# Linear attention with a mixture-of-experts layer on eight cores: accumulations begun by their own first matmul, tile 0's numerators ahead of the chunk states, and paced weight loads

## The chip, the cores and the metric

One Trainium2 chip, eight of its cores, one program on all of them with different data and no traffic between them. The metric is the device time in microseconds (us) of the slowest core. Engines are named TensorE (PE in the profile), VectorE (DVE), ScalarE (ACT), GpSimd (POOL) and SyncE (SP), the last of which only issues transfers here.

## The reference, cut to what matters

`x` is 4 sequences of 512 tokens with 128 features. First a linear attention of 16 heads of 8 features, in chunks with a running state; then a residual and a layer norm; then a feed-forward layer of 64 experts of width 88 and a shared one of width 176, weighted by a router; then a residual and a layer norm.

```python
q = (elu(q) + 1) * scale;  k = elu(k) + 1
attn = einsum('bhld,bhmd->bhlm', qi, ki) * causal
num  = einsum('bhlm,bhme->bhle', attn, vi) + einsum('bhld,bhde->bhle', qi, S)
den  = attn.sum(-1) + einsum('bhld,bhd->bhl', qi, Z)
S, Z = S + einsum('bhmd,bhme->bhde', ki, vi), Z + ki.sum(2)
x = layernorm(x + (num / den) @ W_out.T)
scores = sigmoid(x @ gate_w.T)        # group top 2 sums, best 4 groups of 8, top 8 experts
rw = 2.5 * scores / sum of the chosen scores, zero elsewhere
x = layernorm(x + sum over experts of rw * mlp(x) + mlp_shared(x))
```

## The kernel before, in words

A core owns 256 tokens (two tiles of 128) of one sequence and reads the up to 256 tokens ahead of them as `in_b`; it works out its own starting state. The own tokens are taken as four chunks of 64 (`CHUNKS`), the heads as four quads (`QUADS`). Each engine's instructions stand in one stream written out by hand, in `build`; semaphores with a wait for a count order the streams.

**Attention (TensorE lines 595 to 701).** After the projections, line 620 multiplies the zero tile `idle` into the whole of bank 1 with `start=True`, so that what follows in this bank (the denominators `denb` and the output `yb[0]`) can be added with `start=False`. Line 624 forms the centred output weights in `kwb`, the `scores` are 64 small matmuls (line 634), line 644 forms the state of the tokens ahead (`st0`), and line 649 transposes the keys of three chunks beside the centred weights in bank 0, which ScalarE copies to `kw` in one instruction (line 312, `s_kt` to `s_kw`). VectorE makes half of the allowed attention (line 422), the product for the denominators (`prod`, line 429) and the masked starting state (`sm0`, line 432).

Then, in this order, TensorE runs: `residual(0)` (line 665); the denominators (line 677, after `s_prod`); `carried` of both tiles with `sm0` (line 661), which begins the numerators `numt`; the chunk states (line 685, eight fp32 passes, after `s_kw`) and `residual(1)`, which releases VectorE's `sma` (line 435); `attended(0)` (line 656, 32 small matmuls that add values to `numt[0]`); `carried(0)` with `sma`, whose end releases `divide(0)` (line 442, `s_num`); `attended(1)` and two `carried` of tile 1; `output(0)` and `output(1)` (line 669, each after its own `divide`); and the first four matmuls of the narrow feed-forward units 0 and 1 (`narrow`, line 708) between the two `variance` (line 673). VectorE does `divide(0)`, `divide(1)`, `unscaled(0)`, `unscaled(1)` (`yt`, line 447), then `normalise` (lines 451 and 452) and `tokens_lower` (`x1l`, line 458). An fp32 matmul runs as two passes and is two instructions in the profile.

**Router (VectorE lines 492 to 542).** A chain on VectorE alone: `sfc` (line 494, from ScalarE's `th`), 16 searches for maxima (line 499), the group choice, `masked` (line 516), `choice` (line 522), the top 8, the weights `rwd`. The products of units 0 to 3 (line 473) stand between its links. TensorE transposes `rwd` (line 792) between the gate matmuls of unit 7 and its up matmuls, and everything that follows needs what it returns.

**Feed-forward (TensorE lines 734 to 817).** The 23 weight units (384 KB each) are loaded by SyncE at line 207, one transfer a unit, all issued one after the other from the landing of `in_a` on, into a place of their own each (`raw`). From unit 2 on a unit's gate and up weights are split into an upper part `wh` and a lower part `wl`, and each of the products is three fp32r matmuls (lines 741, 742, 745). GpSimd copies the upper parts of the units in `POOL_UPPER` (line 269) and subtracts for the lower parts of all (line 276); ScalarE copies the other upper parts (line 345, `split`), each between two `silu` (line 351). `gate(7)` waits until the lower part of unit 7 is there; `up(u)` waits for an earlier unit's product, because three banks are shared in turn.

Of the kernel before, what the change touches and what calls it, by code (L numbers as in the profile page):

```python
# [10 lines left out]
P = 128  # L11
OWN = BATCH * SEQ // CORES
TILES = OWN // P
# [26 lines left out]
FUTURE = -1.0e30  # L40

NARROW = 2
POOL_UPPER = (2, 3, 4, 5, 6)
EARLY = 8
W_SLOTS, H_SLOTS, SIL_SLOTS, U_BANKS = 8, 12, 4, 3
LAST = UNITS - 1

A_X = 0
A_WQ = A_X + OWN
# [15 lines left out]
MADE = {name: n + 1 for n, name in enumerate(("zero", "ident", "twice", "future", "twiceb", "futureb", "centre",  # L65
                                             "below", "bown", "seen"))}
SET = {name: n + 1 for n, name in enumerate(("ones", "vx", "mean"))}


def build(nc, a_in, b_in, router_in, w_units, out):  # L70
# [8 lines left out]
    with ctx:  # L79
# [10 lines left out]
        x_own = [in_a[:, A_X + P * t:A_X + P * t + P] for t in range(TILES)]  # L90
# [109 lines left out]
        @block.sync  # L200
        def _(sp):
            sp.dma_start(in_a[:, :], a_in).then_inc(s_in_a, 16)
            sp.dma_start(in_b[:, :], b_in).then_inc(s_in_b, 16)
            sp.dma_start(in_router[:, :], router_in).then_inc(s_in_router, 16)
            sp.wait_ge(s_in_a, 16)
            for u in range(UNITS):
                sp.dma_start(raw[:, u, :], w_units[u]).then_inc(s_raw[u], 16)
            sp.wait_ge(s_yo, 1)
            sp.dma_start(out[:, 0, :], yo[:, 0, :]).then_inc(s_out, 16)
            sp.wait_ge(s_out, 16 * TILES)  # L210

        @block.gpsimd
        def _(pool):
# [53 lines left out]
            def upper_weights(u):  # L267
                pool.wait_ge(s_raw[u], 16)
                G.tensor_copy(wh[:, u % W_SLOTS, :], raw[:, u, 0:GU]).then_inc(s_whp, 1)  # L269

            def lower_weights(u):
                if u in POOL_UPPER:
                    pool.wait_ge(s_whp, 1 + POOL_UPPER.index(u))
                else:
                    pool.wait_ge(s_wh, u - POOL_UPPER[-1])
                G.tensor_tensor(wl[:, u % W_SLOTS, :], raw[:, u, 0:GU], wh[:, u % W_SLOTS, :].bitcast(f32),  # L276
                                ALU.subtract).then_inc(s_wl, 1)

            for u in POOL_UPPER:
                upper_weights(u)  # L280
                lower_weights(u)
            for u in range(POOL_UPPER[-1] + 1, UNITS):
                lower_weights(u)
# [2 lines left out]
        def _(act):  # L286
# [54 lines left out]
            def split(u):  # L341
                act.wait_ge(s_raw[u], 16)
                if u >= NARROW + W_SLOTS:
                    act.wait_ge(s_u, u + 1 - W_SLOTS)
                S.activation(wh[:, u % W_SLOTS, :], raw[:, u, 0:GU], ACT.Copy).then_inc(s_wh, 1)  # L345
# [6 lines left out]

            silu(0)
            silu(1)
            split(7)
            silu(2)
            split(8)
            silu(3)
            split(9)
            silu(4)  # L360
            split(10)
            silu(5)
            silu(6)
            act.wait_ge(s_rtt, 1)
# [226 lines left out]
        def _(pe):  # L591
# [23 lines left out]
            for c in range(CHUNKS):  # L615
                last = mm(vdb[:, E * c:E * c + E], xd[:, c].rearrange("p n k -> p (n k)"), wv, start=True, stop=True, skip_group_check=True)
            last.then_inc(s_vd_p, 1)
            pe.wait_ge(s_idle, 1)
            pe.wait_ge(s_fq, 1)
            mm(bank[:, 1, :].rearrange("p (k c) -> p k c", k=4), idle[:, :],  # L620
               idle[:, :].unsqueeze(1).to_broadcast([P, 4, P]), start=True, stop=False, skip_group_check=True)
            pe.wait_ge(s_fk, 1)
            pe.wait_ge(s_made, MADE["centre"])
            mm(kwb[:, 0:P], wo, centre[:, :], start=True, stop=True, skip_group_check=True)

            pe.wait_ge(s_qxv, 1)
            pe.wait_ge(s_qxa, 2)
            pe.wait_ge(s_qxp, 1)
# [17 lines left out]
            last.then_inc(s_st, 1)  # L646
            pe.wait_ge(s_fkd, 1)
            for c in range(CHUNKS - 1):
                last = transpose(kwb[:, P + P * c:2 * P + P * c], fkd[:, c].rearrange("p n k -> p (n k)"), ident[:, :])
            last.then_inc(s_kt, 1)  # L650

            def attended(t):
                for c in (2 * t, 2 * t + 1):
                    for r in range(PAIRS):
                        for g in range(QUADS):
                            mm(numt[t][QW * g:QW * g + QW, HALF * (c % 2):HALF * (c % 2) + HALF], vx[:, c, g, r, :],
                               att[:, g, c, r, :], start=False, stop=False, skip_group_check=True)

            def carried(t, state, first, start=False):
                lo = P * t + HALF * first  # L660
                return mm(numt[t][:, HALF * first:P], state, fq[:, lo:P * t + P], start=start, stop=not start,  # L661
                          skip_group_check=True)

            def residual(t):
                return mm(yb[t], centre[:, :], x_own[t], start=(t == 1), stop=False, skip_group_check=True)

            def output(t):
                pe.wait_ge(s_ao, t + 1)
                mm(yb[t], woc, aot[:, t, :], start=False, stop=True, skip_group_check=True).then_inc(s_y, 1)

            def variance(t):
                pe.wait_ge(s_sq, t + 1)
                mm(varb[t], mean[:, :], sq[:, t, :], start=True, stop=True, skip_group_check=True).then_inc(s_var, 1)

            residual(0)
            pe.wait_ge(s_prod, 1)
            mm(denb, bown[:, :], prod[:, :], start=False, stop=True, skip_group_check=True).then_inc(s_den, 1)
            pe.wait_ge(s_sm0, 1)
            pe.wait_ge(s_vd, 1)
            for t in range(TILES):  # L680
                carried(t, sm0[:, :], 0, True)
            pe.wait_ge(s_kw, 1)
            for n, chunks in ((0, (0,)), (1, (0, 1)), (2, (2,))):
                for c in chunks:
                    mm(partb[:, P * n:P * n + P], kw[:, 1 + c, :], vd[:, c, :], start=(c == chunks[0]),  # L685
                       stop=(c == chunks[-1]), skip_group_check=True)
            residual(1).then_inc(s_states, 1)
            pe.wait_ge(s_vx, 2)
            pe.wait_ge(s_att_a, 1)
            pe.wait_ge(s_att_v, 1)  # L690
            attended(0)
            pe.wait_ge(s_sma, 1)
            carried(0, sma[:, 0, :], 1).then_inc(s_num, 1)
            pe.wait_ge(s_att_a, 2)
            pe.wait_ge(s_att_v, 2)
            attended(1)
            carried(1, sma[:, 1, :], 0)
            carried(1, sma[:, 2, :], 1).then_inc(s_num, 1)
            pe.wait_ge(s_set, SET["mean"])
            output(0)  # L700
            output(1)

            def narrow(u, t, part, tokens):

                dst = (ubank(u) if part else gbank(u))
                for c in range(CPU):
                    col = P * (CPU * part + c)
                    last = mm(dst[:, OWN * c + P * t:OWN * c + P * t + P], raw[:, u, col:col + P],  # L708
                              tokens[:, P * t:P * t + P], start=True, stop=True, skip_group_check=True)
                return last  # L710

            pe.wait_ge(s_yt, 1)
            pe.wait_ge(s_raw[0], 16)
            narrow(0, 0, 1, yt)
            variance(0)
            pe.wait_ge(s_yt, 2)
            narrow(0, 1, 1, yt).then_inc(s_u, 1)
# [158 lines left out]
```

## Time and profile before

| what | us |
|---|---|
| the three timed runs | 80.88, 81.56, 81.85 |
| their median | 81.56 |
| the profiled execution's own time | 81.52 |
| its span on the slowest core (core 1) | 80.0 |
| spans of the eight cores | 78.0 to 80.0 |
| busy on core 1: TensorE, VectorE, GpSimd, ScalarE | 72.2, 49.8, 35.7, 34.3 |

The span runs from a core's first instruction to its last; the time of an execution is that of the slowest core and holds some 1.5 us around its span. TensorE matmuls overlap in their last part, so the distance from one start to the next says more than a duration. "idle before <-" names what ended a wait.

### The profile page before, as it was taken

Reading aid. Unit: us, or ns where it says so; the run is one execution under the profiler, and the core shown is the slowest. Engines: PE = TensorE matmul, PEld = TensorE weight load, DVE = VectorE, ACT = ScalarE, POOL = GpSimd, SP = SyncE. Lnnn points to the kernel's source line nnn. Section 1 sums busy time; section 2 is a strip of 40 time slices with the busy share of each in tenths; the row PEclk is TensorE's granted clock in tenths of the full one; section 3 lists DMA queues with packets and bytes.
Section 4 is the critical chain, followed back from the end, with each engine's and each line's share of the span. In section 5 each row is a group of like instructions: output and inputs, shape, how many; then the busy total and the mean of one; then the engine's idle time right before and its main releaser. Section 6 shows DMA issues by size and latency. Waiting matters only on the chain.

```text
span 80.0 us, 2065 instructions; the slowest of 8 cores (78.0 to 80.0 us)
## 1 busy us (share of the span) xinstructions
PE 72.2 (90%) x676; PEld 67.4 (84%) x676; DVE 49.8 (62%) x121; ACT 34.3 (43%) x67; POOL 35.7 (45%) x45
## 2 busy tenths in 40 slices
PE   4999989889988798899999999999999999999900
PEld 1279878779978697799999999999999999999900
DVE  3428892234898997999996163556655655663170
ACT  4116573048894712770505325533355222119040
POOL 4924638999949830296062360566544400000000
PEclk9999999999999999999999999999999999999999
DMA  0859989999999999940000000000000000000002
GB/s 0 244 88 267 286 244 258 319 337 321 347 333 332 308 341 304 344 168 16 0 0 0 0 8 0 4 0 0 0 0 0 8 0 0 0 0 0 0 8 66
DMA packets 4042, 9.90 MB, mean 124 GB/s; under 512 B 448, under 2 KB 832, under 8 KB 4032
## 3 DMA queue, kind: packets, MB, share of 16 engines
q1 hardware_dynamic: 3888, 9.70, 39.1%
q8 instruction: 6, 0.10, 0.5%
q10 hardware_dynamic: 144, 0.07, 0.3%
q14 instruction: 4, 0.03, 0.2%
HBM read 9.64 MB, written 0.13 MB: 122 GB/s over the span
## 4 chain that ended last, share of the span: by engine, by line
PE 69%; DVE 15%; issue 8%; ACT 3%; DVEq 1%; ACTq 0%
PE bank L772 25%; PE bank L741 10%; PE bank L742 9%; PE bank L745 9%; PE bank L708 4%; PE bank L597 2%; PE bank L601 2%; PE bank L661 2%; DVE sfc L494 2%; DVE gsort L499 1%; DVE hid L473 1%; DVE choice L522 1%; PE bank L685 1%; PE bank L606 1%; DVE yo L582 1%
## 5 line engine op out<-in xcount | busy, mean ns | idle before, releaser
L276 POOL TENSOR_TENSOR wl<-raw,wh 128x512 fp32r<-128x512 f32 x21 | 26.7, 1280 | 21.0 <-ACT wh L345 20.3
L741 PE MATMUL bank<-x1h,wh 128*128 128x256 f32 x84 | 25.4, 303 | 1.6 <-DVE hid L473 1.6
L351 ACT ACTIVATE sil<-bank 128x512 f32<-128x512 f32 x23 | 13.6, 597 | 27.6 <-PE bank L745 27.5
L742 PE MATMUL bank<-x1h,wl 128*128 128x256 f32 x84 | 23.8, 284 | 0.0
L745 PE MATMUL bank<-x1l,wh 128*128 128x256 f32 x84 | 23.8, 284 | 0.0
L772 PE MATMUL bank<-raw,hid 128*128 128x128 f32 x184 | 23.1, 275 | 0.0
L772 PEld LDWEIGHTS bank<-raw,hid 128*128 128x128 f32 x184 | 21.9, 192 | 0.2 <-issue 0.2
L741 PEld LDWEIGHTS bank<-x1h,wh 128*128 128x128 f32 x84 | 16.0, 190 | 2.1 <-issue 2.1
L475 DVE TENSOR_TENSOR bank<-bank,sil 128x512 f32<-128x512 f32 x14 | 9.8, 698 | 10.9 <-ACT sil L351 10.9
L745 PEld LDWEIGHTS bank<-x1l,wh 128*128 128x128 f32 x84 | 15.9, 190 | 0.0
L742 PEld LDWEIGHTS bank<-x1h,wl 128*128 128x128 f32 x84 | 15.9, 190 | 0.0
L483 DVE TENSOR_TENSOR hid<-bank,rt 128x512 f32<-128x512 f32 x14 | 9.7, 691 | 2.0 <-PE bank L772 1.7
L345 ACT ACTIVATE wh<-raw 128x512 fp32r<-128x512 f32 x16 | 10.0, 625 | 0.0
L473 DVE TENSOR_TENSOR hid<-bank,sil 128x512 f32<-128x512 f32 x8 | 5.3, 680 | 0.0
L483 DVE TENSOR_TENSOR hid<-hid,bank 128x512 f32<-128x512 f32 x8 | 5.0, 681 | 0.2 <-DVE bank L547 0.2
L269 POOL CAST wh<-raw 128x512 fp32r<-128x512 f32 x5 | 3.1, 623 | 1.4 <-DMA raw<-w_units 1.4
L597 PE MATMUL bank<-const-bfloat16-1.0 128*128 128x512 bf16 x4 | 1.9, 619 | 1.1 <-PEq L868 1.1
L322 ACT ACTIVATE sq<-yt 128x128 f32<-128x128 f32 x2 | 0.6, 310 | 4.2 <-DVE yt L447 4.2
L708 PE MATMUL bank<-yt,raw 128*128 128x128 f32 x16 | 2.4, 281 | 0.0
L708 PE MATMUL bank<-x1t,raw 128*128 128x128 f32 x16 | 2.2, 282 | 0.0
L246 POOL TENSOR_SCALAR qx<-fq,in_a 128x256 f32<-128x256 f32 x1 | 0.9, 927 | 2.6 <-DVE fq L393 2.6
L708 PEld LDWEIGHTS bank<-yt,raw 128*128 128x128 f32 x16 | 2.0, 191 | 0.0
(128 smaller groups left out, 74.6 us busy)
## 6 DMA issues: line engine op xcount, KB each, us to landing
raw<-w_units SPq DMA_DIRECT2D x23, 384.0 KB, 13.1
in_a<-a_in SPq DMA_DIRECT2D x1, 259.0 KB, 2.9
in_b<-b_in SPq DMA_DIRECT2D x1, 256.0 KB, 3.2
in_router<-router_in SPq DMA_DIRECT2D x1, 64.0 KB, 3.8
out<-yo SPq DMA_DIRECT2D x1, 64.0 KB, 1.7
out<-yo ACTq DMA_DIRECT2D x1, 64.0 KB, 1.6
```

The costliest lines, as they stand in the source:

```text
L276: G.tensor_tensor(wl[:, u % W_SLOTS, :], raw[:, u, 0:GU], wh[:, u % W_SLOTS, :].bitcast(f32), ALU.subtract).then_inc(s_wl, 1)
L345: S.activation(wh[:, u % W_SLOTS, :], raw[:, u, 0:GU], ACT.Copy).then_inc(s_wh, 1)
L351: S.activation(sil[:, u % SIL_SLOTS, :], gbank(u), ACT.Silu).then_inc(s_sil, 1)
L473: V.tensor_tensor(slot(u), ubank(u), sil[:, u % SIL_SLOTS, :], ALU.mult).then_inc(s_p, 1)
L475: V.tensor_tensor(ubank(u), ubank(u), sil[:, u % SIL_SLOTS, :], ALU.mult).then_inc(s_p, 1)
L483: V.tensor_tensor(slot(u).rearrange("p (c t) -> p c t", c=CPU), src, weights, ALU.mult)\
L597: mm(bank[:, 6, :], one.to_broadcast([P, P]), one.to_broadcast([P, 4 * P]), start=True, stop=True, skip_group_check=True)
L708: last = mm(dst[:, OWN * c + P * t:OWN * c + P * t + P], raw[:, u, col:col + P], tokens[:, P * t:P * t + P], start=True, stop=True, skip_g ...
L741: mm(own, big, x1h[:, :], start=True, stop=False, skip_group_check=True)
L742: mm(own, small, x1h[:, :], start=False, stop=False, skip_group_check=True)
L745: last = mm(own, big, x1l[:, :], start=False, stop=True, skip_group_check=True)
L772: last = mm(outb[t], slot(u)[:, OWN * c + P * t:OWN * c + P * t + P], raw[:, u, GU + P * c:GU + P * c + P], start=False, stop=stop and c = ...
```

## The change

- SyncE: the transfers of units 3 to 7 each wait until the unit three before has landed (`IN_FLIGHT`, `PACED`); units 8 to 22 follow in the same queue.
- GpSimd copies the upper part of unit 7 too (`POOL_UPPER`), and waits between the copy and the subtraction of unit 6 until VectorE has finished both `x1l` (`s_x1l`).
- ScalarE: without `split(7)`; `split(8)`, `(9)`, `(10)` stand one place earlier each, ahead of `silu(2)`, `silu(3)` and `silu(4)`.
- TensorE: the zero matmul over bank 1 is gone; `denb` and `yb[0]` begin with `start=True`. A zero matmul of 128 columns begins `numt[0]` instead. The centred output weights are formed behind the key transposes and release `s_kt`. `attended(0)` runs ahead of the chunk states; the denominators, `residual(0)` and the two `carried` with `sm0` come after them, and both `carried` with `sma` only after `attended(1)`. The wait for `mean` stands ahead of the first `variance`.

```diff
--- before.py
+++ after.py
@@ -40,10 +40,11 @@
 FUTURE = -1.0e30
 
 NARROW = 2
-POOL_UPPER = (2, 3, 4, 5, 6)
+POOL_UPPER = (2, 3, 4, 5, 6, 7)
 EARLY = 8
 W_SLOTS, H_SLOTS, SIL_SLOTS, U_BANKS = 8, 12, 4, 3
 LAST = UNITS - 1
+IN_FLIGHT, PACED = 3, 8
 
 A_X = 0
 A_WQ = A_X + OWN
@@ -204,6 +205,8 @@
             sp.dma_start(in_router[:, :], router_in).then_inc(s_in_router, 16)
             sp.wait_ge(s_in_a, 16)
             for u in range(UNITS):
+                if IN_FLIGHT <= u < PACED:
+                    sp.wait_ge(s_raw[u - IN_FLIGHT], 16)
                 sp.dma_start(raw[:, u, :], w_units[u]).then_inc(s_raw[u], 16)
             sp.wait_ge(s_yo, 1)
             sp.dma_start(out[:, 0, :], yo[:, 0, :]).then_inc(s_out, 16)
@@ -278,6 +281,8 @@
 
             for u in POOL_UPPER:
                 upper_weights(u)
+                if u == POOL_UPPER[-2]:
+                    pool.wait_ge(s_x1l, TILES)
                 lower_weights(u)
             for u in range(POOL_UPPER[-1] + 1, UNITS):
                 lower_weights(u)
@@ -352,13 +357,12 @@
 
             silu(0)
             silu(1)
-            split(7)
+            split(8)
             silu(2)
-            split(8)
+            split(9)
             silu(3)
-            split(9)
+            split(10)
             silu(4)
-            split(10)
             silu(5)
             silu(6)
             act.wait_ge(s_rtt, 1)
@@ -615,14 +619,7 @@
             for c in range(CHUNKS):
                 last = mm(vdb[:, E * c:E * c + E], xd[:, c].rearrange("p n k -> p (n k)"), wv, start=True, stop=True, skip_group_check=True)
             last.then_inc(s_vd_p, 1)
-            pe.wait_ge(s_idle, 1)
-            pe.wait_ge(s_fq, 1)
-            mm(bank[:, 1, :].rearrange("p (k c) -> p k c", k=4), idle[:, :],
-               idle[:, :].unsqueeze(1).to_broadcast([P, 4, P]), start=True, stop=False, skip_group_check=True)
             pe.wait_ge(s_fk, 1)
-            pe.wait_ge(s_made, MADE["centre"])
-            mm(kwb[:, 0:P], wo, centre[:, :], start=True, stop=True, skip_group_check=True)
-
             pe.wait_ge(s_qxv, 1)
             pe.wait_ge(s_qxa, 2)
             pe.wait_ge(s_qxp, 1)
@@ -646,8 +643,9 @@
             last.then_inc(s_st, 1)
             pe.wait_ge(s_fkd, 1)
             for c in range(CHUNKS - 1):
-                last = transpose(kwb[:, P + P * c:2 * P + P * c], fkd[:, c].rearrange("p n k -> p (n k)"), ident[:, :])
-            last.then_inc(s_kt, 1)
+                transpose(kwb[:, P + P * c:2 * P + P * c], fkd[:, c].rearrange("p n k -> p (n k)"), ident[:, :])
+            pe.wait_ge(s_made, MADE["centre"])
+            mm(kwb[:, 0:P], wo, centre[:, :], start=True, stop=True, skip_group_check=True).then_inc(s_kt, 1)
 
             def attended(t):
                 for c in (2 * t, 2 * t + 1):
@@ -662,7 +660,7 @@
                           skip_group_check=True)
 
             def residual(t):
-                return mm(yb[t], centre[:, :], x_own[t], start=(t == 1), stop=False, skip_group_check=True)
+                return mm(yb[t], centre[:, :], x_own[t], start=True, stop=False, skip_group_check=True)
 
             def output(t):
                 pe.wait_ge(s_ao, t + 1)
@@ -672,33 +670,33 @@
                 pe.wait_ge(s_sq, t + 1)
                 mm(varb[t], mean[:, :], sq[:, t, :], start=True, stop=True, skip_group_check=True).then_inc(s_var, 1)
 
-            residual(0)
-            pe.wait_ge(s_prod, 1)
-            mm(denb, bown[:, :], prod[:, :], start=False, stop=True, skip_group_check=True).then_inc(s_den, 1)
-            pe.wait_ge(s_sm0, 1)
+            pe.wait_ge(s_idle, 1)
             pe.wait_ge(s_vd, 1)
-            for t in range(TILES):
-                carried(t, sm0[:, :], 0, True)
+            mm(numt[0], idle[:, :], idle[:, :], start=True, stop=False, skip_group_check=True)
+            pe.wait_ge(s_vx, 2)
+            pe.wait_ge(s_att_a, 1)
+            pe.wait_ge(s_att_v, 1)
+            attended(0)
             pe.wait_ge(s_kw, 1)
             for n, chunks in ((0, (0,)), (1, (0, 1)), (2, (2,))):
                 for c in chunks:
                     mm(partb[:, P * n:P * n + P], kw[:, 1 + c, :], vd[:, c, :], start=(c == chunks[0]),
                        stop=(c == chunks[-1]), skip_group_check=True)
             residual(1).then_inc(s_states, 1)
-            pe.wait_ge(s_vx, 2)
-            pe.wait_ge(s_att_a, 1)
-            pe.wait_ge(s_att_v, 1)
-            attended(0)
-            pe.wait_ge(s_sma, 1)
-            carried(0, sma[:, 0, :], 1).then_inc(s_num, 1)
+            pe.wait_ge(s_prod, 1)
+            mm(denb, bown[:, :], prod[:, :], start=True, stop=True, skip_group_check=True)
+            residual(0).then_inc(s_den, 1)
+            pe.wait_ge(s_sm0, 1)
+            carried(0, sm0[:, :], 0)
+            carried(1, sm0[:, :], 0, True)
             pe.wait_ge(s_att_a, 2)
             pe.wait_ge(s_att_v, 2)
             attended(1)
+            pe.wait_ge(s_sma, 1)
+            carried(0, sma[:, 0, :], 1).then_inc(s_num, 1)
             carried(1, sma[:, 1, :], 0)
             carried(1, sma[:, 2, :], 1).then_inc(s_num, 1)
-            pe.wait_ge(s_set, SET["mean"])
             output(0)
-            output(1)
 
             def narrow(u, t, part, tokens):
 
@@ -709,9 +707,11 @@
                               tokens[:, P * t:P * t + P], start=True, stop=True, skip_group_check=True)
                 return last
 
+            output(1)
             pe.wait_ge(s_yt, 1)
             pe.wait_ge(s_raw[0], 16)
             narrow(0, 0, 1, yt)
+            pe.wait_ge(s_set, SET["mean"])
             variance(0)
             pe.wait_ge(s_yt, 2)
             narrow(0, 1, 1, yt).then_inc(s_u, 1)
```

## Rows read from the trace of the kernel before

**Rows 1.** Spans and mean granted TensorE clock of each core (0 and 1).

```profile
core 0: 78.5 us, clock 1.000
core 1: 80.0 us, clock 1.000
```

**Rows 2.** Windows, core 1: busy time of PE, PEld, DVE, ACT, POOL; clock, DMA.

```profile
48.00:60.00 12.00, 12.00 (x105) 12.00 (x104) 6.73 (x10) 5.58 (x10) 5.95 (x5) 1.00 0.00 1
```

**Rows 3.** Timeline, TensorE of core 1: start us, us, engine, line, operation, count, idle.

```profile
7.91 0.38 PE L620 MATMUL bank<-idle 128*128 128x512 bf16 x1
...
8.55 1.20 PE L634 MATMUL bank<-qx,fk 32*64 32x128 f32 x64
...
11.22 0.67 PE L677 MATMUL bank<-prod,bown 128*128 128x256 f32 x2 [0.28 <-DVE prod L429]
...
12.17 1.06 PE L685 MATMUL bank<-vd,kw 128*128 128x128 f32 x8
...
13.38 0.65 PE L656 MATMUL bank<-att,vx 128*32 128x64 f32 x32
14.26 0.41 PE L661 MATMUL bank<-fq,sma 128*128 128x64 f32 x2 [0.23 <-DVE sma L435]
...
15.18 0.66 PE L661 MATMUL bank<-fq,sma 128*128 128x128 f32 x4
15.68 0.44 PE L669 MATMUL bank<-aot,kw 128*128 128x128 f32 x2
16.46 0.46 PE L669 MATMUL bank<-aot,kw 128*128 128x128 f32 x2 [0.34 <-DVE aot L442]
16.77 0.68 PE L708 MATMUL bank<-yt,raw 128*128 128x128 f32 x4
```

**Rows 4.** Timeline, VectorE of core 1, attention.

```profile
9.96 0.66 DVE L422 TENSOR_SCALAR att<-bank 128x512 f32<-128x512 f32 x1
...
13.56 0.56 DVE L435 TENSOR_TENSOR sma<-bank,bown 128x384 f32<-128x384 f32 x1 [1.62 <-PE bank L665]
14.85 0.29 DVE L442 SCALAR_TENSOR_TENSOR aot<-rd,bank 128x128 f32<-128x128 f32 x1 [0.73 <-PE bank L661]
...
16.23 0.29 DVE L447 COPY yt<-bank 128x128 f32<-128x128 f32 x1
17.02 0.29 DVE L447 COPY yt<-bank 128x128 f32<-128x128 f32 x1 [0.51 <-PE bank L669]
```

**Rows 5.** Timeline, ScalarE of core 1: the copy of keys and centred weights.

```profile
10.82 0.60 ACT L312 ACTIVATE kw<-bank 128x512 f32<-128x512 f32 x1 [0.38 <-PE bank L649]
```

**Rows 6.** Timeline, VectorE of core 1, router.

```profile
19.99 0.93 DVE L458 TENSOR_TENSOR x1l<-x1t,x1h 128x128 fp32r<-128x128 f32 x2
...
21.15 1.21 DVE L494 SCALAR_TENSOR_TENSOR sfc<-th,biasp 128x128 f32<-128x128 f32 x1 [0.23 <-ACT th L337]
...
26.03 1.26 DVE L516 SCALAR_TENSOR_TENSOR masked<-gleft,sfc 128x128 f32<-128x128 f32 x1
...
27.82 1.00 DVE L522 TENSOR_SCALAR choice<-masked 128x128 f32<-128x128 f32 x1
```

**Rows 7.** Timeline, GpSimd of core 1: first copy (unit 2), unit 6, units 7 to 9.

```profile
12.22 0.61 POOL L269 CAST wh<-raw 128x512 fp32r<-128x512 f32 x1 [1.39 <-DMA raw<-w_units]
...
20.92 1.28 POOL L276 TENSOR_TENSOR wl<-raw,wh 128x512 fp32r<-128x512 f32 x1
23.36 3.78 POOL L276 TENSOR_TENSOR wl<-raw,wh 128x512 fp32r<-128x512 f32 x3 [1.16 <-ACT wh L345]
```

**Rows 8.** Timeline, VectorE of core 0, router.

```profile
20.32 1.28 DVE L458 TENSOR_TENSOR x1l<-x1t,x1h 128x128 fp32r<-128x128 f32 x2
21.52 0.28 DVE L494 SCALAR_TENSOR_TENSOR sfc<-th,biasp 128x128 f32<-128x128 f32 x1
...
26.91 0.71 DVE L522 TENSOR_SCALAR choice<-masked 128x128 f32<-128x128 f32 x1
```

**Rows 9.** Timeline, GpSimd of core 0: subtraction of unit 6.

```profile
19.98 1.27 POOL L276 TENSOR_TENSOR wl<-raw,wh 128x512 fp32r<-128x512 f32 x1
```

**Rows 10.** One line's view, L207 on core 1: issue to landing of 23 units.

```profile
DMA to landing us min/median/max: 4.7/13.1/16.6
```

## The prediction

> **What bounds the kernel now.** I first read the list of cores [rows 1]: core 1 needs 80.0 us, core 0 has the same work and the same clock and needs 78.5, and all eight cores lie between 78.0 and 80.0. The granted clock is full on both, so it explains nothing. The windows come next: from 48 to 60 us TensorE is busy 12.00 of 12.00 us [rows 2], and so it is nearly everywhere behind the router. The end of the run is therefore the moment at which the router's answer reaches TensorE plus a fixed stretch of matmuls. What is left to win lies ahead of that: the attention, and the router chain on VectorE, on which TensorE waits in several short pieces.
>
> The router chain shows why core 1 is the slowest. Its `choice` (line 522) ends at 27.82 + 1.00 = 28.82 us [rows 6], on core 0 at 26.91 + 0.71 = 27.62 [rows 8]. These 1.20 us make most of the 1.5 us between the spans, although core 0 began `x1l` 0.33 us later (20.32 against 19.99). The durations tell where the time goes. `sfc`, an operation on two tiles in SBUF, takes 1.21 us on core 1 and 0.28 us on core 0. On core 1 it lies over GpSimd's subtraction of unit 6, which ends at 20.92 + 1.28 = 22.20 [rows 7], and `sfc` ends at 22.36, 0.16 us behind it. On core 0 the same subtraction runs from 19.98 to 21.25 [rows 9] and meets `x1l` instead, which takes 1.28 us for two. `masked` behaves likewise: the three subtractions that begin at 23.36 end at 27.14, and `masked` ends at 26.03 + 1.26 = 27.29, 0.15 behind them; `choice` is held in the same way by the next one. So GpSimd's phase against VectorE's chain sets when the router is done.
>
> **Part 1, TensorE up to the outputs, on core 1.** The zero matmul over bank 1 and the centred weights stand between 7.91 and 8.55 us [rows 3], 0.64 us for both. Both leave the place ahead of the scores. The scores need VectorE's and GpSimd's `qx`, so I give core 1 only 0.1 us of it (0 to 0.64 are the ends). Cores whose `in_b` lands late have TensorE itself as the limit there; core 0 ran 0.33 us behind core 1 at `x1l` and should catch up with it.
>
> - `kw` (ScalarE) begins at 10.82 [rows 5]. It now waits for the centred weights too, two passes of about 0.12 us, less the 0.1 gained: 10.94, end 11.54. The step to TensorE is 0.14 us (`sma` ends at 13.56 + 0.56 = 14.12, its reader starts at 14.26 [rows 3, 4]), so the chunk states can begin at 11.68.
> - `attended(0)` needs `att`, which ends at 9.96 + 0.66 = 10.62 [rows 4]. It begins at about 10.8, behind the new zero matmul (a quarter of the old one's columns, 0.1 us), and takes 0.58 to 0.65 us [rows 3]: it fits ahead of 11.68 and costs nothing. If `att` or the values came 0.3 us later, it would cost what it exceeds.
> - Chunk states and `residual(1)` take 13.38 - 12.17 = 1.21 us, to 12.89. `sma` begins 13.56 - 12.17 = 1.39 us after the chunk states' start: 13.07 to 13.63. Denominators and two `carried` take 12.17 - 11.22 = 0.95, `residual(0)` 0.24: 14.08. `attended(1)`, 0.60: 14.68. By then `sma` has long been there, so the wait of 0.23 us ahead of 14.26 is gone.
> - `carried(0)` at 14.68 releases `divide(0)` 14.85 - 14.26 = 0.59 us later: 15.27. It now stands behind `attended(1)` too. `output(0)` can start at 15.27 + 0.29 + 0.14 = 15.70, where it was 15.68. The old order had tile 0 early and tile 1 late; the new has both together. `carried(1)` at 14.80 releases `output(1)` 16.46 - 15.18 = 1.28 us later: 16.08, 0.38 earlier.
> - `unscaled(0)` starts 17.02 - 16.46 = 0.56 us behind `output(0)`: 16.26 (16.23 before [rows 4]), and the first narrow matmul 0.29 + 0.14 later, at 16.69 against 16.77. Behind it TensorE is in order as before.
>
> So the reordering gives `output(1)` 0.4 us and leaves the rest of the chain 0.08 us, because the next matmul reads tile 0. I take 0.1 us on core 1 and 0.43 on a core like core 0; the ends are -0.2 (`kw` later than worked out, all in line behind it) and 0.5. The denominators and `residual(0)` end at about 12.89 + 0.5 + 0.24 = 13.63, and the inverse behind them is two ScalarE operations of half the size of `kw` (0.60 us [rows 5]): with two steps at most 1.48 us, 15.11, ahead of `divide(0)` at 15.27. Here `x1l` begins at 19.89 us on both cores. The waits moved to `mean` and the earlier `split(8)` to `(10)` cost nothing: `mean` was made at the start.
>
> **Part 2, GpSimd and the router.** With the new wait GpSimd stands still while VectorE makes `x1l`. I find no row of `x1l` without a subtraction or copy over it; `yt` of the same size takes 0.29 us [rows 4], so two take 0.58 (the ends are 0.45 and the 0.93 of rows 6). With the step of 0.14 us the subtraction of unit 6 begins at W = 19.89 + 0.58 + 0.14 = 20.61 us. `sfc` is ready at 21.15 - 0.10 = 21.05 and is held until W + 1.28 + 0.16 = 22.05 us. Before it ended at 22.36 on core 1, but at 21.80 on core 0: the wait takes the collision from `x1l` and gives it to `sfc`, on every core.
>
> Then GpSimd goes on without a pause, since it copies unit 7 itself. From the first copy at 12.22 to the subtraction at 20.92 [rows 7] are 8.70 us, four subtractions of 1.26 and five stretches for a copy and its gaps, so 0.73 each. Subtractions then end at W + 1.28 (unit 6), + 3.27 (7), + 4.53 (8), + 5.79 (9) and + 7.05 (10). `masked` was ready 26.03 - 22.36 = 3.67 us after the end of `sfc`, so at W + 5.11. It falls into unit 9 and ends at W + 5.94. `choice` begins 27.82 - 27.29 = 0.53 later, falls into unit 10 and ends at about W + 7.15 = 27.76 us.
>
> Against 28.82 on core 1 that is 1.06 us earlier; against 27.62 on core 0 it is 0.14 later. Of the 1.06, 0.1 is part 1, some 0.2 the shorter `sfc`, and the rest is that units 7 to 10 no longer begin at 23.36 behind ScalarE's copy of unit 7.
>
> A rule of the Trainium skill bears on this (SBUF — State Buffer, section "Who interferes with whom"): a VectorE instruction with two SBUF inputs and a GpSimd instruction that reads SBUF exclude each other, and whichever starts first holds the shared ports for its whole length. By that rule nothing is slowed in proportion: each of the four VectorE operations ends just behind a subtraction, and the trace agrees with 0.16 and 0.15 us. By it the new wait is a poor shield, for it lets the subtraction start 0.4 us before `sfc`. It is the mechanism from which the sum above goes, and the sum stands on the rows alone.
>
> **Part 3, the paced transfers.** Unit 2 landed at 12.2 us on core 1, for which GpSimd waited 1.39 us [rows 7]. With three in flight units 0 to 2 share the queues with nothing behind them; I take unit 2 at 11 to 12.2. That lets GpSimd finish unit 5 and the copy of unit 6 by 18.9 to 20.7, mostly ahead of W. If only at 20.7, W is 20.9 and 0.3 us is lost. The later units are not on the path: ScalarE reads unit u + 5 only behind the `silu` of unit u.
>
> **The sum.** Core 1: 80.0 - 1.06 = 78.94. Core 0: 78.5 + 0.14 = 78.64. The execution's time stood 81.52 - 80.0 = 1.52 us over the span: 80.46. I add nothing to speak of for a core that is late for another reason and forecast 80.5 us. The profiled execution (81.52) and the median (81.56) agree, so no correction is made. Its own range is 80.0 to 81.1.
>
> **Rivals.**
> - *The slowest core was never bound by this phase.* The run ends with the slowest of eight, and a landing or a stall somewhere in the attention may delay one core in each execution by 0.5 to 0.8 us whatever the order. For it speaks that the timed runs of before spread by 1 us; against it that core 1's excess is accounted for by rows 6 and 7. It gives 78.6 + 0.7 + 1.5 = 80.8 to 81.4 us; I say 81.2.
> - *Slower: pacing starves the splitting.* With three in flight a unit lands every L/3, L being the time from issue to landing. With 4.7 us, the least seen [rows 10], unit 7 lands at 12.2 + 5 x 4.7 / 3 = 20.0, in time for GpSimd's copy at W + 1.28 = 21.9. The rest of rows 10 is time in a queue, which is short now. It decides from L = 5.8 us on. With 7 us unit 7 lands at 23.9, GpSimd stands 2.0 us, and ScalarE stands in `split(8)` with `silu(2)` behind it, on which VectorE's products and TensorE's banks wait: 80.5 + 2.0 = 82.5 us. Against it: 4.7 us was measured with two other inputs in the queues.
> - *The change does more than I count:* part 1 gains its 0.4 us whole, if TensorE finds the second tile's data early enough to close up later, and `sfc` gets in ahead of the subtraction (GpSimd slow to wake). Then `sfc` ends 0.7 us earlier and `masked` may fall one subtraction earlier: 79.6 us.
>
> **How the numbers follow.** Forecast 0.48, unbound core 0.30, slower 0.11, more 0.11. A measurement of this kernel tells about 1% from no change, so faster means under 80.74 and slower over 82.38. Of the forecast's 0.48, 0.36 lies under 80.74, with 0.11 of the last and 0.03 of the first rival: 0.50. Slower has the 0.08 of the pacing case that reach so far. The remaining 0.42 is no change to tell. The range runs from 79.6 to 81.8 us: it takes in the first rival and leaves out most of the slow one and the edge of the fast one.
>
> **What would show it.** In the profile after: the scores no later than now and TensorE without a wait ahead of the carried states; `output(0)` waiting for `divide(0)`, the two outputs some 0.4 us apart, the first narrow matmul less than 0.5 us earlier on core 1; `x1l` near 0.6 us for two on every core; the subtraction of unit 6 at its end, and `sfc` held to about 1 us on every core; five subtractions at the distances above, `choice` ending near 27.8 us on most cores, and spans closer together than 78.0 to 80.0. I am wrong if `sfc` shows 0.28 us, if ScalarE or GpSimd waits on a transfer past 20 us, if `attended(0)` delays the chunk states, or if the slowest core is late for a reason ahead of `x1l`.

## The result and the profile after

| | before | after |
|---|---|---|
| median of 20 runs each, us | 81.56 | 81.07 |
| ratio, 95% interval | | 0.9954 (0.9932 to 0.9976) |
| profiled execution: its time and slowest span, us | 81.52, 80.0 | 81.08, 79.3 |
| spans of the eight cores, us | 78.0 to 80.0 | 78.8 to 79.3 |

In this comparison the kernel after is 0.5 us faster by the medians and 0.5% by the ratio. I had forecast 80.5 us, 1.1 us or 1.3% less, so the measured gain is between a third and a half of the forecast one. The ratios compare only executions close to each kernel's fastest, which in the experiments leaves out many executions of the kernel before with one late core, the very thing at stake here, so I give the medians over all runs too.

The list of cores after the change (three of eight) shows them close together, as forecast; but all are longer than core 0 was in [rows 1]:

```profile
core 0: 79.0 us, clock 0.994
core 1: 78.9 us, clock 0.989
...
core 7: 79.3 us, clock 0.995
```

Core 7 is now the slowest. Its windows answer to [rows 2]: TensorE is as full as before behind the router.

```profile
48.00:60.00 12.00, 12.00 (x105) 12.00 (x104) 6.96 (x10) 5.91 (x11) 6.46 (x5) 1.00 0.01 2
```

The timeline of TensorE on core 7 answers to [rows 3]:

```profile
8.61 1.20 PE L631 MATMUL bank<-qx,fk 32*64 32x128 f32 x64
...
10.69 0.39 PE L648 MATMUL bank<-centre,in_b 128*128 128x128 f32 x2
10.92 0.22 PE L675 MATMUL bank<-idle 128*128 128x128 bf16 x1
11.07 0.65 PE L654 MATMUL bank<-att,vx 128*32 128x64 f32 x32
11.92 1.13 PE L683 MATMUL bank<-vd,kw 128*128 128x128 f32 x8 [0.20 <-ACT kw L317]
...
14.89 0.88 PE L659 MATMUL bank<-fq,sma 128*128 128x64 f32 x6
15.94 0.91 PE L667 MATMUL bank<-aot,kw 128*128 128x128 f32 x4 [0.17 <-DVE aot L446]
17.09 0.57 PE L706 MATMUL bank<-yt,raw 128*128 128x128 f32 x3 [0.25 <-DVE yt L451]
```

Three short waits stand in these rows, as before, but at other places: for `kw` ahead of the chunk states, for `divide(0)` ahead of the outputs, for `yt` ahead of the first narrow matmul. The narrow matmul starts at 17.09 us, on core 1 before it was 16.77. VectorE and ScalarE of the same core, answering to [rows 4, 5]:

```profile
15.51 0.29 DVE L446 SCALAR_TENSOR_TENSOR aot<-rd,bank 128x128 f32<-128x128 f32 x1 [1.57 <-PE bank L659]
15.95 0.29 DVE L446 SCALAR_TENSOR_TENSOR aot<-rd,bank 128x128 f32<-128x128 f32 x1 [0.16 <-PE bank L659]
16.51 0.29 DVE L451 COPY yt<-bank 128x128 f32<-128x128 f32 x1 [0.27 <-PE bank L667]
```

```profile
11.18 0.60 ACT L317 ACTIVATE kw<-bank 128x512 f32<-128x512 f32 x1 [0.68 <-PE bank L648]
```

The router on VectorE and the subtractions on GpSimd of core 7, answering to [rows 6 to 9]:

```profile
20.29 0.48 DVE L462 TENSOR_TENSOR x1l<-x1t,x1h 128x128 fp32r<-128x128 f32 x2
21.48 0.93 DVE L498 SCALAR_TENSOR_TENSOR sfc<-th,biasp 128x128 f32<-128x128 f32 x1 [0.70 <-ACT th L342]
...
26.09 0.86 DVE L520 SCALAR_TENSOR_TENSOR masked<-gleft,sfc 128x128 f32<-128x128 f32 x1
27.46 0.70 DVE L526 TENSOR_SCALAR choice<-masked 128x128 f32<-128x128 f32 x1
```

```profile
20.98 1.27 POOL L279 TENSOR_TENSOR wl<-raw,wh 128x512 fp32r<-128x512 f32 x1 [1.11 <-DVE x1l L462]
22.20 0.68 POOL L272 CAST wh<-raw 128x512 fp32r<-128x512 f32 x1
23.02 5.06 POOL L279 TENSOR_TENSOR wl<-raw,wh 128x512 fp32r<-128x512 f32 x4
```

GpSimd waits 1.11 us for `x1l`, which is undisturbed at 0.48 us for two, and then starts the subtraction over which `sfc` is held: 0.93 us, ending at 22.41, 0.16 behind the subtraction. `masked` and `choice` are held by the subtractions of units 9 and 10, as forecast, and `choice` ends at 28.16 us.

Five more cores look like this one. On cores 0 and 2 GpSimd had waited for transfers (1.94 us ahead of unit 3 on core 0), so that the subtraction of unit 5 lies over `x1l` and `sfc` runs free. Core 0:

```profile
20.26 1.78 DVE L462 TENSOR_TENSOR x1l<-x1t,x1h 128x128 fp32r<-128x128 f32 x2
21.97 0.28 DVE L498 SCALAR_TENSOR_TENSOR sfc<-th,biasp 128x128 f32<-128x128 f32 x1
```

```profile
20.02 1.27 POOL L279 TENSOR_TENSOR wl<-raw,wh 128x512 fp32r<-128x512 f32 x1
```

Its `choice` ends at 28.15 us, where the others do. The view of the line with the weight transfers (core 7) answers to [rows 10]:

```profile
DMA to landing us min/median/max: 3.7/8.2/14.4
```

The smallest time to landing is under the 5.8 us at which I had the pacing decide, but it is taken over all 23 units, not units 3 to 7 alone. On core 0 ScalarE does stand for units 9 and 10:

```profile
24.88 0.64 ACT L350 ACTIVATE wh<-raw 128x512 fp32r<-128x512 f32 x1 [0.99 <-DMA raw<-w_units]
...
27.36 0.63 ACT L350 ACTIVATE wh<-raw 128x512 fp32r<-128x512 f32 x1 [1.35 <-DMA raw<-w_units]
```

### The profile page after: what moved, and what is told of

It is laid out like the page before. It is cut to its first block, busy times and chain, and to the rows that moved or that the text cites. A ratio compares the mean times of both kernels' runs of the same rounds, so it can differ in the third digit from the quotient of the medians.

```text
span 78.9 us, 2070 instructions; the slowest of 8 cores (78.8 to 79.3 us)
## 1 busy us (share of the span) xinstructions
PE 71.6 (91%) x676; PEld 66.8 (85%) x676; DVE 48.3 (61%) x121; ACT 33.8 (43%) x66; POOL 36.4 (46%) x46
## 4 chain that ended last, share of the span: by engine, by line
PE 75%; DVE 11%; issue 5%; ACT 3%; POOL 1%; DVEq 1%; ACTq 0%; POOLq 0%
PE bank L772 26%; PE bank L741 11%; PE bank L745 10%; PE bank L742 10%; PE bank L706 4%; PE bank L601 2%; PE bank L605 2%; DVE hid L477 2%; PE bank L631 2%; DVE gsort L503 1%; PE bank L683 1%; POOL qx L249 1%; DVE sfc L498 1%; PE bank L667 1%; PE bank L610 1%
## 5 line engine op out<-in xcount | busy, mean ns | idle before, releaser
L279 POOL TENSOR_TENSOR wl<-raw,wh 128x512 fp32r<-128x512 f32 x21 | 26.8, 1283 | 20.7 <-ACT wh L350 18.6
L350 ACT ACTIVATE wh<-raw 128x512 fp32r<-128x512 f32 x15 | 9.4, 625 | 0.0
L272 POOL CAST wh<-raw 128x512 fp32r<-128x512 f32 x6 | 3.8, 641 | 0.0
L580 DVE BATCH_NORM_STATS2 bns<-bank 128x6 f32<-128x128 f32 x2 | 0.6, 298 | 2.2 <-PE bank L772 2.2
```

## The experiments

Twelve runs in three sets, each with the kernel before run beside it. Its median was 81.0, 81.26 and 80.94 us in these sets, 81.56 in the first comparison. The first two sets ran on one chip, the third on another.

### Which part does it

`e1_pe_only` takes TensorE's stream from after and the rest from before; `e2_rest_only` the other way round.

> TensorE's stream as after the change, SyncE, GpSimd and ScalarE as before. Theory (the router's end goes by GpSimd's phase, and the new order of TensorE gives almost nothing): x1l begins at 20.2 to 20.3 us on most cores, choice ends anywhere from 27.6 to 28.8 us by core as before, 81.3 to 81.6 us, ratio to before 0.997 to 1.001. Rival (the reordering is where the measured 0.5 us come from): about 81.1 us, ratio 0.993 to 0.996.

> TensorE's stream as before the change, SyncE, GpSimd and ScalarE as after. Theory: the other side of the same split. x1l begins near 20.3 us, the subtraction of unit 6 at 21.0 us on most cores, sfc is held to about 0.95 us, choice ends near 28.2 us on all cores, about 81.1 us, ratio to before 0.993 to 0.997. Rival (the reordering gives it): ratio 0.998 to 1.002.

Measured: `e1_pe_only` 81.73 us median, ratio 1.0009 (0.9945 to 1.0072), `e2_rest_only` 81.61 us, 1.0100 (1.0057 to 1.0142), beside 81.0 of the kernel before. By time neither shows the gain. The ratio of `e1_pe_only` lies in the range expected, its time above it; the ratio expected of `e2_rest_only` was wrong in size and sign. The traces are much as the theory had them. With the old GpSimd stream two cores of one execution differ by 1.6 us of span (VectorE of cores 0 and 3 in `e1_pe_only`; spans 79.9 and 78.3, granted clocks 1.000 and 0.993):

```profile
19.99 1.12 DVE L458 TENSOR_TENSOR x1l<-x1t,x1h 128x128 fp32r<-128x128 f32 x2
21.16 1.39 DVE L494 SCALAR_TENSOR_TENSOR sfc<-th,biasp 128x128 f32<-128x128 f32 x1
26.22 1.06 DVE L516 SCALAR_TENSOR_TENSOR masked<-gleft,sfc 128x128 f32<-128x128 f32 x1
27.80 1.21 DVE L522 TENSOR_SCALAR choice<-masked 128x128 f32<-128x128 f32 x1
...
20.17 1.07 DVE L458 TENSOR_TENSOR x1l<-x1t,x1h 128x128 fp32r<-128x128 f32 x2
21.34 0.29 DVE L494 SCALAR_TENSOR_TENSOR sfc<-th,biasp 128x128 f32<-128x128 f32 x1
25.31 0.92 DVE L516 SCALAR_TENSOR_TENSOR masked<-gleft,sfc 128x128 f32<-128x128 f32 x1
26.75 0.70 DVE L522 TENSOR_SCALAR choice<-masked 128x128 f32<-128x128 f32 x1
```

The core that began `x1l` earlier ends `choice` 1.56 us later. And the old TensorE stream begins `x1l` earlier than the new one where the scores start alike: at 20.05 us in `e2_rest_only`, core 7, with the scores at 8.61 (first row, and VectorE), against 20.29 on core 7 after:

```profile
8.61 0.66 PE L638 MATMUL bank<-qx,fk 32*64 32x128 f32 x27
```

```profile
20.05 0.48 DVE L462 TENSOR_TENSOR x1l<-x1t,x1h 128x128 fp32r<-128x128 f32 x2
```

So the reordering itself costs about 0.2 us there. It earns that back only on cores whose scores started late before: up to 8.93 us in the profile of the kernel before, at most 8.61 after.

### Pacing, and the wait for x1l

`e3_no_pacing` and `e4_no_x1l_wait` each take one thing out of the kernel after:

```diff
-                if IN_FLIGHT <= u < PACED:
-                    sp.wait_ge(s_raw[u - IN_FLIGHT], 16)
```

```diff
-                if u == POOL_UPPER[-2]:
-                    pool.wait_ge(s_x1l, TILES)
```

> The kernel after with all weight transfers issued at once. Theory (pacing is off the path): the last unit lands near 36 to 37 us instead of up to 40 us, unit 7 before 19 us instead of up to 22 us, and the time is that of the kernel after within 0.2%, ratio to before 0.993 to 0.997. Rival 1 (pacing is what lets GpSimd be in time, through an early unit 2): unit 2 lands at 12 us or later, some cores start the subtraction of unit 6 late, 81.3 to 81.6 us. Rival 2 (pacing costs, for it makes units 3 to 10 late on some cores): 80.7 us, ratio 0.990.

> The kernel after without GpSimd's wait for x1l. Theory (the wait only moves the collision from x1l to sfc): on cores whose GpSimd is early the subtraction of unit 6 lies over x1l, sfc takes 0.28 us, units 7 to 10 come earlier, and choice ends at 27.3 to 28.1 us; slowest core near the kernel after, ratio to before 0.991 to 0.997. Rival (the wait is a shield and gives the gain): choice ends later than 28.5 us on some core and the time is 81.4 us or more, ratio 0.998 to 1.002.

Measured: 80.95 us, ratio 1.0040 (1.0004 to 1.0076), and 81.02 us, 1.0022 (0.9977 to 1.0067). The ratios lie above those expected, as the yardstick itself was faster on this chip, so they don't tell the theories apart. The kernel after was not in this set. In the next one, on the same chip, its median stood 0.05 us above that of the kernel before; here the two stand 0.05 below and 0.02 above. So neither part shows a half microsecond. Without the wait the collision is where GpSimd happens to be (`choice` ends between 27.16 and 28.22 us by core): on core 4 it is `x1l` that takes 1.65 us and `sfc` runs free.

```profile
20.25 1.65 DVE L460 TENSOR_TENSOR x1l<-x1t,x1h 128x128 fp32r<-128x128 f32 x2
21.82 0.28 DVE L496 SCALAR_TENSOR_TENSOR sfc<-th,biasp 128x128 f32<-128x128 f32 x1
```

### The kernel after again, the wait moved to sfc, unit 8 held back, tile 0 first

> The kernel after itself, as a yardstick on the chip of this set. The sets of runs differ in the time of the kernel before (81.56 us in one, 81.0 in the other), so the ratio may be 0.995 as first measured or, where the kernel before has fewer late cores, nearer 1.003, between the ratios of the variants without pacing and without the wait. Either way the spans of its cores lie between 78.0 and 79.5 us with most near 78.9, while those of the kernel before lie near 78.2 with single ones at 79.5 to 80.3.

Measured: 81.31 us against 81.26 before (six runs of it), ratio 1.013 (1.0047 to 1.0211). The first comparison's 0.5 us is not there in this set. Over all executions the kernel before has a median core of 78.2 to 78.3 us in the three sets, and one core at least over 79.5 us in 17 of 35, 18 of 28 and 5 of 11 executions. The kernel after has a median core of 78.9 (first comparison) and 78.8 us, and a core over 79.5 us in 1 of 20 and in 2 of 6. The change trades a single long core in about half the executions for eight middling ones. Whether that is a gain depends on how often the kernel before has its long core.

> The kernel after, but GpSimd's wait ahead of the subtraction of unit 6 is for the end of sfc and not for x1l. Theory (sfc is the collision that the wait creates, and each held operation ends 0.1 to 0.15 us behind a subtraction): sfc 0.28 us from about 21.4, subtraction of unit 6 from 21.9, masked ready at 25.4 and held to 26.6 by unit 8, choice ends at 27.8 us against 28.13: 0.3 us less, ratio to the kernel after 0.996. Rival (only the router's own operations count, collisions are cover for something else): no difference to the kernel after.

```diff
-                    pool.wait_ge(s_x1l, TILES)
+                    pool.wait_ge(s_sfc, 1)
```

Measured: 80.82 us, ratio to before 1.0080 (1.0034 to 1.0126). The median is 0.5 us below that of the kernel after beside it, whose own ratio is 1.013, and the two intervals overlap. VectorE of core 2:

```profile
21.43 0.29 DVE L498 SCALAR_TENSOR_TENSOR sfc<-th,biasp 128x128 f32<-128x128 f32 x1 [0.31 <-ACT th L342]
25.41 1.20 DVE L520 SCALAR_TENSOR_TENSOR masked<-gleft,sfc 128x128 f32<-128x128 f32 x1
27.13 0.69 DVE L526 TENSOR_SCALAR choice<-masked 128x128 f32<-128x128 f32 x1
```

`sfc` is free, `masked` is held until 26.61 by unit 8 and `choice` ends at 27.82: each number of the expectation. Two thirds of a microsecond won at `sfc` shrink to 0.3 at `choice`, because `masked` then waits longer.

> As the variant with the wait for sfc, and GpSimd also waits until choice is done before it subtracts for unit 8 and later. Theory: masked takes 0.3 us and ends near 25.7, choice ends near 26.4 us, 1.7 us earlier than after the change; TensorE's own matmuls then limit, rtb is transposed near 29.8 us against 31.25, spans 77.3 to 77.8 us, time 79.4 to 79.8 us, ratio to the kernel after 0.98 to 0.985. Rival (GpSimd's work for units 8 and up is as urgent): gate(8) waits for its lower part, and the time is that of the kernel after or more.

```diff
-                    pool.wait_ge(s_x1l, TILES)
+                    pool.wait_ge(s_sfc, 1)
                 lower_weights(u)
+            pool.wait_ge(s_route, 6)
             for u in range(POOL_UPPER[-1] + 1, UNITS):
```

Measured: 80.59 us, ratio to before 1.0037 (0.9998 to 1.0075). `choice` ended where expected, but the time was 0.8 us above the range. VectorE of core 5 and TensorE behind it:

```profile
25.42 0.29 DVE L521 SCALAR_TENSOR_TENSOR masked<-gleft,sfc 128x128 f32<-128x128 f32 x1
26.23 0.22 DVE L527 TENSOR_SCALAR choice<-masked 128x128 f32<-128x128 f32 x1
28.05 1.30 DVE L539 SCALAR_TENSOR_TENSOR wt<-left,s 128x128 f32<-128x128 f32 x1 [0.17 <-DVE left L535]
```

```profile
30.71 0.50 PE L793 MATMUL bank<-ident,rwd 128*128 128x128 f32 x2 [0.53 <-DVE rwd L546]
```

The hold ended at `choice`, and the next operation with two SBUF inputs, `wt`, was held in its place; TensorE waited 0.53 us for `rwd`. My expectation had left `wt` out.

> The kernel after, but the last addition to tile 0's numerators stands ahead of attended(1) again. Theory (the new order makes tile 0 late, and the first narrow matmul reads tile 0): divide(0) begins near 14.9 us instead of 15.5, output(0) near 15.5 instead of 15.94, the first narrow matmul near 16.8 instead of 17.06, x1l near 20.0 instead of 20.25; all behind it moves by that, 0.25 us or 0.3%. Rival (the step at the narrow matmuls is set by tile 1): x1l unchanged, no difference.

```diff
+            pe.wait_ge(s_sma, 1)
+            carried(0, sma[:, 0, :], 1).then_inc(s_num, 1)
             pe.wait_ge(s_att_a, 2)
             pe.wait_ge(s_att_v, 2)
             attended(1)
-            pe.wait_ge(s_sma, 1)
-            carried(0, sma[:, 0, :], 1).then_inc(s_num, 1)
```

Measured: 81.06 us, ratio to before 1.0082 (1.0033 to 1.0131). In the profile of core 5 TensorE and VectorE moved as expected, and somewhat further:

```profile
15.55 0.44 PE L667 MATMUL bank<-aot,kw 128*128 128x128 f32 x2
...
16.64 0.68 PE L706 MATMUL bank<-yt,raw 128*128 128x128 f32 x4
```

```profile
19.85 0.48 DVE L462 TENSOR_TENSOR x1l<-x1t,x1h 128x128 fp32r<-128x128 f32 x2
...
27.04 0.70 DVE L526 TENSOR_SCALAR choice<-masked 128x128 f32<-128x128 f32 x1
```

On the same core of the kernel after `x1l` began at 20.25 us and `choice` ended at 28.13: they are 0.40 and 0.39 us earlier. By time the difference to the kernel after beside it (81.31) has the expected size but is within the spread of the runs.

### Both holds, and each part again under them

`e9_hold_rw` holds unit 6 for `sfc` and unit 8 for both `rwd`, without pacing; `e10_hold_rw_tile0` adds the order of `e8_tile0_first`; `e11_hold_rw_old_pe` has TensorE's stream of before; `e12_hold_rw_paced` has the pacing.

```diff
-                    pool.wait_ge(s_x1l, TILES)
+                    pool.wait_ge(s_sfc, 1)
                 lower_weights(u)
+            pool.wait_ge(s_rw, TILES)
             for u in range(POOL_UPPER[-1] + 1, UNITS):
```

> The kernel after, with GpSimd waiting for sfc ahead of the subtraction of unit 6 and for both rwd ahead of unit 8, and with all weight transfers issued at once. Theory (with the holds every router operation runs free, wt too, which took 1.26 us under unit 9 when GpSimd was held for choice only; and without pacing no core waits for units 8 to 10): masked 0.29, choice 0.22, wt 0.29 us, TensorE's own matmuls set rtb at about 30.2 us, spans 77.5 to 78.3 us, 79.9 to 80.1 us. Rival (unit 8's lower part now comes too late): gate(8) waits near 31.5 us and the time is 80.5 us or more.

> The same with the last addition to tile 0's numerators ahead of attended(1). Theory: all from the first narrow matmul on is 0.3 to 0.4 us earlier, as x1l was by 0.39 us in the variant with this order alone, and nothing behind can take it back, as GpSimd follows VectorE: spans 77.2 to 77.9 us, 79.5 to 79.8 us, the fastest of all. Rival (TensorE's matmuls ahead of rtb are already late for another reason): as the variant without it.

> The same holds and no pacing, with TensorE's stream as before the change. It weighs the reordering with the collisions out of the way. Theory (at the same start of the scores the new order begins x1l 0.14 to 0.2 us later, and gains up to 0.28 us where the scores were held up by TensorE): within 0.15 us of the variant with the new stream, 79.8 to 80.1 us. Rival (the reordering is a gain that the collisions had hidden): 0.3 us or more slower than that variant.

> The variant with both holds and the new stream, but with three transfers in flight as in the kernel after. It is the price of the pacing alone. Theory (with pacing units 8 to 10 land at 23 to 28 us on one core in eight, and ScalarE stands in split with silu behind it): one or two cores of the eight 0.3 to 0.8 us longer in most executions, time 0.3 to 0.5 us above the variant without pacing. Rival (pacing is free): the same time.

| | median us | ratio to before (80.94 us) |
|---|---|---|
| e9_hold_rw | 79.47 | 0.987 (0.982 to 0.992) |
| e10_hold_rw_tile0 | 78.96 | 0.982 (0.976 to 0.988) |
| e11_hold_rw_old_pe | 79.45 | 0.986 (0.978 to 0.993) |
| e12_hold_rw_paced | 79.50 | 0.988 (0.982 to 0.994) |

VectorE of core 4 in `e10_hold_rw_tile0`, and GpSimd beside it:

```profile
21.11 0.28 DVE L497 SCALAR_TENSOR_TENSOR sfc<-th,biasp 128x128 f32<-128x128 f32 x1
25.07 0.29 DVE L519 SCALAR_TENSOR_TENSOR masked<-gleft,sfc 128x128 f32<-128x128 f32 x1
25.88 0.22 DVE L525 TENSOR_SCALAR choice<-masked 128x128 f32<-128x128 f32 x1
27.70 0.29 DVE L537 SCALAR_TENSOR_TENSOR wt<-left,s 128x128 f32<-128x128 f32 x1 [0.17 <-DVE left L533]
```

```profile
23.59 1.30 POOL L277 TENSOR_TENSOR wl<-raw,wh 128x512 fp32r<-128x512 f32 x1
29.45 7.49 POOL L277 TENSOR_TENSOR wl<-raw,wh 128x512 fp32r<-128x512 f32 x6 [4.56 <-DVE rwd L544]
```

All four router operations run free, GpSimd stands still for 4.56 us, and that shows in no loss: the kernel is 2.0 us faster than the one before beside it, four times the 0.5 us of the first comparison. `e9_hold_rw`, `e10_hold_rw_tile0` and `e11_hold_rw_old_pe` were each 0.35 to 0.55 us faster than their ranges; in `e9_hold_rw` TensorE had no wait ahead of the transposes, which start at 29.93 us on core 0, where I had 30.2. The new stream and the old are equal (79.47, 79.45): the reordering as made is worth nothing, and the rival that collisions had hidden its gain falls. With tile 0 first the median is 0.5 us lower (six runs each, and the intervals overlap); the slowest span is only 0.2 us shorter in the median (77.45 against 77.65), and the rest lies in the frame around it. Pacing costs 0.03 us, so my theory that it costs 0.3 to 0.5 us falls too: transfers that come late with it do occur (ScalarE waits 0.84 us on core 5 of `e12_hold_rw_paced`), but the span is no longer for it (77.5 us, the others 76.9 to 77.7).

## Why the prediction was wrong

**The phase of GpSimd bounds the router: right.** The spans closed up (the eight lie within 1.0 us in the median of the 20 executions after, within 1.8 us in the first set's 35 of the kernel before), all cores show `sfc` or `x1l` held, and with nearly every collision of the router taken out the kernel is 1.5 us faster than the one before (`e9_hold_rw`). The steps between the operations came out to 0.03 us: counted from W, the start of unit 6's subtraction, `sfc` was to end at W + 1.44 and `choice` at W + 7.15; on core 7 they did at W + 1.43 and W + 7.18. `x1l` undisturbed took 0.48 us where I took 0.58, and GpSimd's wake 0.21 where I took 0.14. I had both `x1l` undisturbed and `sfc` held on every core; cores 0 and 2 show the opposite. The rule of the Trainium skill that I cited ahead (SBUF — State Buffer, section "Who interferes with whom") agrees with `sfc`: 0.93 us behind a subtraction, 0.29 without. I counted `choice` under this rule on two SBUF inputs, though it reads one tensor; `choice` was held all the same, 0.70 us against 0.22.

**Part 1, the gain of 0.1 us and `x1l` at 19.89 us: wrong, and this is the step that failed.** `x1l` began at 20.29 us on core 7, and on no core but core 2 (19.84) before 20.16. Two terms of the sum were too small.

- *The start of the chunk states.* On core 7 they began at 11.92 us, not at 11.68: 0.24 of the 0.40 us. I had the scores at 8.45 us on all cores, and they start at 8.61 on five; `kw` came 0.08 us later behind them than I had counted. Nor is an earlier start of the scores passed on. On core 1 they started at 8.35 us and `kw` at 11.08, 0.14 later than my 10.94. In the old stream (`e2_rest_only`, cores 0 and 2) scores at 8.33 and 8.57 have `kw` at 10.85 and 10.84. What holds it there is not shown.
- *The step to the first narrow matmul.* It starts 0.58 us behind the start of the copy of `yt` (0.55 on the other cores), where I had added up 0.43: the other 0.15.

Between the two, from the chunk states to `output(0)`, I had 4.02 us, and so it was. The sign was wrong as well as the size: on core 1 `x1l` began at 20.17 us, 0.18 later than before, where I had it 0.1 earlier, and on core 0 at 20.26, 0.06 earlier and not 0.43. Where the scores start alike, the old stream (`e2_rest_only`, core 7) has `output(0)` at 15.74 us and `x1l` at 20.05, the new one 15.94 and 20.29: the order alone loses 0.2 us, where by my sum it lost nothing. Putting tile 0 first (`e8_tile0_first`) brings 0.40 us.

**The slowest core.** `choice` ended at 28.16 us instead of 27.76, the span was 79.3 instead of 78.94. This 0.36 us of the miss is thus part 1 over again.

**The frame around the span: wrong by 0.26 us.** I took 81.52 - 80.0 = 1.52 us as fixed. It is 81.08 - 79.3 = 1.78 in the profiled execution after. Over all executions its median is 1.85 us after, 1.55 before, 2.26 for `e2_rest_only` and 1.52 for `e10_hold_rw_tile0`. The two errors together, 0.36 + 0.26, make the forecast's 80.46 into the 81.08 us of the profiled execution. Why the frame grows is open: if cores start at different moments, a late starter counts more when all spans are alike, but no trace here has a common clock for the cores, and the small frame of `e10_hold_rw_tile0` does not speak for it.

**Pacing.** I had it harmless unless the time to landing passed 5.8 us. It is harmless, but my reasons were not what showed. Units 9 and 10 kept ScalarE waiting 0.99 and 1.35 us on core 0, past 20 us, which I had named as a sign of being wrong; its span is 79.0 us like the others'. I had the subtraction of unit 5 and the copy of unit 6 done by 20.7 us at the latest; on core 0 they ended at 21.91, so that W was 22.25, but then `sfc` was not held and `choice` ended no later. That the pacing lets GpSimd start early was not needed either: without it the time was 81.0 us (`e3_no_pacing`), like that of the kernel before beside it.

**The size.** The gain of 1.06 us that I counted was core 1's in one execution, and against a core like core 0 I had a loss of 0.14 us. The median core after is at 78.9 us, against 78.2 to 78.3 before in the three sets: the loss was larger. My first rival, "the slowest core was never bound by this phase", is not what happened; that its price, 81.2 us, lies nearest to the measured 81.07 is luck.

## What to carry to other kernels

When two engines exclude each other, a wait that shields one operation can hand the collision to the next one. List every operation of the critical chain that is seen to be held (here those with two SBUF inputs, and `choice` with one) and hold the other engine's work past the last of them, if its results are needed late (here 4.56 us of standing cost nothing). A group of matmuls put ahead on the way to the first consumer delays that consumer: order by what the next reader takes, here tile 0. And read the gain on all cores and in many executions: what shortens the slowest core of the profiled one may lengthen the median core.

## What the runs showed of the hardware

- A held operation ends shortly behind the GpSimd subtraction, however long it was held. `sfc`, `masked` and `wt` (0.28 to 0.29 us free, up to 1.39 held) end 0.14 to 0.16 us behind it in the profiles of before, after, `e1_pe_only` and `e7_hold8`; `choice` (0.22 us free, 0.69 to 1.21 held) ends 0.07 to 0.10 us behind it. Both are less than the operation's own length; why is not shown. An end won ahead of a held operation is lost up to GpSimd's next boundary.
- Differences of 0.5% between these kernels did not carry over from one set of runs to the next: the ratio of after to before was 0.9954 (0.9932 to 0.9976) in the first comparison and 1.013 (1.0047 to 1.0211) in the second set. The kernel before alone had 81.56, 81.0, 81.26 and 80.94 us.
